# Router logits by quarters in four column groups, one copy and one turn per block, and two-block loops written out

### What is the reference?

```python
x = x + 0.5 * L0_ffn(layernorm(x))   # twice: top-1 of 8 experts, weight = softmax probability
x = x + 0.5 * L1_ffn(layernorm(x))   # twice: router of two layers, top-2 of 8 experts
x = x + 0.5 * L2_ffn(layernorm(x))   # twice: gate, up and down each routed, top-2 of 8
x = x + 0.5 * L3_ffn(layernorm(x))   # twice: top-2 of 16 routed experts and 2 shared ones

def _moe_linear(x, router_w, expert_w):          # L2; the others choose in the same way
    logits = x @ router_w.T
    vals, idx = jax.lax.top_k(logits, K)
    probs = jax.nn.softmax(vals, axis=-1)
    combine = jnp.einsum('tk,tke->te', probs, one_hot(idx))
    for e in range(n_exp):
        out = out + combine[:, e:e + 1] * (x @ expert_w[e].T)
```

### What does the change do?

The router weights are padded with zeros to 32 columns. Each layer of logits is four matmuls of 128 tokens instead of one of 512: quarter j goes to partitions 32j to 32j+31 of the bank's first 128 columns. ScalarE copies [128 x 128] instead of [8 or 16 x 512], and one transpose of [128 x 128] takes the place of four. VectorE then reads the four quarters out of 128 columns. The three `logT` tiles shrink, and their clearing at the start is gone. In `two_ahead`, which L0 and L3 use, the hardware loop over the first two blocks becomes a Python loop: their instructions are written out on TensorE, ScalarE and VectorE.

```diff
@@ class Route
+    def pe_logits(self, pe, *layers):
+
+        for i, (router, tokens) in enumerate(layers):
+            for j in range(TPB):
+                mm = pe.matmul(self.bank1[32 * j:32 * j + 32, 0:P], router, tokens(j), start=(i == 0), stop=(i == len(layers) - 1))
+        mm.then_inc(self.logits.sem, 1)
+
     def act_logits_out(self, act, n):
         act.wait_ge(self.logits.sem, self.logits.at(n))
-        src = self.bank1[0:self.W, :]
+        src = self.bank1[:, 0:P]
         if self.bias is None:
-            act.activation(self.logT[0:self.W, :], src, ACT.Copy).then_inc(self.logits_out.sem, 1)
+            act.activation(self.logT[:, :], src, ACT.Copy).then_inc(self.logits_out.sem, 1)
...
     def pe_by_token(self, pe, n):
         pe.wait_ge(self.logits_out.sem, self.logits_out.at(n))
-        for j in range(TPB):
-            mm = pe.transpose(self.bank1[:, j * P:(j + 1) * P], self.logT[:, j * P:(j + 1) * P],
-                              self.k.ident[:, :])
-        mm.then_inc(self.by_token.sem, 1)
+        pe.transpose(self.bank1[:, 0:P], self.logT[:, :], self.k.ident[:, :]).then_inc(self.by_token.sem, 1)
@@ dve_choose
-        dve.tensor_copy(self.tok[:, :, :], self.bank1[:, :].rearrange("p (j w) -> p j w", w=P)[:, :, 0:W])
+        dve.tensor_copy(self.tok[:, :, :], self.bank1[:, 0:P].rearrange("p (j w) -> p j w", j=TPB)[:, :, 0:W])
@@ def two_ahead
-    with eng.Fori(0, NB - 2) as n:
+    for n in range(NB - 2):
         block_of(n, 2)
@@ def top1_ffn (and in the same way in the other stages)
-                pe.matmul(k.bank[1][0:E, :], w["router"], xn[:, bass.ts(n, TB)],
-                          start=True, stop=True).then_inc(route.logits.sem, 1)
+                route.pe_logits(pe, (w["router"], lambda j: xn[:, bass.ds(n * TB + j * P, P)]))
@@ def top2_linear_ffn, down_prepare
-                    for c in range(C):
-                        mm = pe.matmul(k.bank[1][0:E, :], w["router_down"][:, c, :], inter[:, n % 2, c, :],
-                                       start=(c == 0), stop=(c == C - 1))
-                    mm.then_inc(down_route.logits.sem, 1)
+                    down_route.pe_logits(pe, *((w["router_down"][:, c, :], lambda j, c=c: inter[:, n % 2, c, j * P:(j + 1) * P])
+                                               for c in range(C)))
@@ def pieces
+    to_32 = lambda router: np.concatenate([router, np.zeros(router.shape[:-1] + (32 - router.shape[-1],), f)], -1)
+    by_quarter = lambda bias: np.tile(to_32(bias), TPB)[:, None]
@@ def build
-        k.logT = {n: k.sbuf(n + "_logT", [P, TB]) for n in ("route", "down_route", "wide_route")}
+        k.logT = {n: k.sbuf(n + "_logT", [P, P]) for n in ("route", "down_route", "wide_route")}
...
-                for t in k.logT.values():
-                    pool.memset(t[:, :], 0.0)
```

More of the change, by code:

```diff
@@ L210, in passed @@
         self.k.passed({n: NB for n in self.names})
+    def pe_logits(self, pe, *layers):
[3 more added lines that the diff above has]
+        mm.then_inc(self.logits.sem, 1)
     def act_logits_out(self, act, n):
         act.wait_ge(self.logits.sem, self.logits.at(n))
-        src = self.bank1[0:self.W, :]
+        src = self.bank1[:, 0:P]
         if self.bias is None:
-            act.activation(self.logT[0:self.W, :], src, ACT.Copy).then_inc(self.logits_out.sem, 1)
+            act.activation(self.logT[:, :], src, ACT.Copy).then_inc(self.logits_out.sem, 1)
         else:
-            act.activation(self.logT[0:self.W, :], src, ACT.Identity, bias=self.bias).then_inc(self.logits_out.sem, 1)
+            act.activation(self.logT[:, :], src, ACT.Identity, bias=self.bias).then_inc(self.logits_out.sem, 1)
     def pe_by_token(self, pe, n):
         pe.wait_ge(self.logits_out.sem, self.logits_out.at(n))
-        for j in range(TPB):
-            mm = pe.transpose(self.bank1[:, j * P:(j + 1) * P], self.logT[:, j * P:(j + 1) * P],
-                              self.k.ident[:, :])
-        mm.then_inc(self.by_token.sem, 1)
+        pe.transpose(self.bank1[:, 0:P], self.logT[:, :], self.k.ident[:, :]).then_inc(self.by_token.sem, 1)
     def dve_weights(self, dve, n):
@@ L354, in pe @@
             pe.wait_ge(self.r_hid.sem, self.r_hid.at(0))
-            pe.matmul(self.k.bank[1][0:8, :], self.w["rw2"], self.hidden[:, :], start=True, stop=True).then_inc(self.route.logits.sem, 1)
+            self.route.pe_logits(pe, (self.w["rw2"], lambda j: self.hidden[:, j * P:(j + 1) * P]))
         elif step == "logits":
@@ L358, in pe @@
             pe.wait_ge(self.norm.normed.sem, self.norm.normed.at(0))
-            pe.matmul(self.route.bank1[0:self.route.W, :], self.w["router_gate_up" if self.stage == "L2" else "router"],
-                      self.xn[:, 0:TB], start=True, stop=True).then_inc(self.route.logits.sem, 1)
+            self.route.pe_logits(pe, (self.w["router_gate_up" if self.stage == "L2" else "router"],
+                                      lambda j: self.xn[:, j * P:(j + 1) * P]))
         elif step == "by_token":
@@ L670, in prepare @@
                     pe.wait_ge(r_hid.sem, r_hid.at(n))
-                    pe.matmul(k.bank[1][0:E, :], w["rw2"], router_hidden[:, :],
-                              start=True, stop=True).then_inc(route.logits.sem, 1)
+                    route.pe_logits(pe, (w["rw2"], lambda j: router_hidden[:, j * P:(j + 1) * P]))
                 elif step == 4:
@@ L864, in prepare @@
                     pe.wait_ge(norm.normed.sem, norm.normed.at(n))
-                    pe.matmul(k.bank[1][0:2 * E, :], w["router_gate_up"], xn[:, bass.ts(n, TB)],
-                              start=True, stop=True).then_inc(route.logits.sem, 1)
+                    route.pe_logits(pe, (w["router_gate_up"], lambda j: xn[:, n * TB + j * P:n * TB + (j + 1) * P]))
                 elif step == 4:
@@ L3061, in pieces @@
             "expert_w": t(a["L0_ffn_expert_w"], 2, 0, 1).reshape(D, -1),
-            "router": a["L0_ffn_router_w"].T, "router_b": a["L0_ffn_router_b"][:, None],
+            "router": to_32(a["L0_ffn_router_w"].T), "router_b": by_quarter(a["L0_ffn_router_b"]),
             "expert_b": np.concatenate([a["L0_ffn_expert_b"]] * 3 + [np.zeros((P - 24, D), f)], 0),
@@ L3065, in pieces @@
         "L1": {
-            "rw1": a["L1_ffn_rw1"], "rb1": a["L1_ffn_rb1"][:, None], "rw2": a["L1_ffn_rw2"],
-            "rb2": a["L1_ffn_rb2"][:, None],
+            "rw1": a["L1_ffn_rw1"], "rb1": a["L1_ffn_rb1"][:, None], "rw2": to_32(a["L1_ffn_rw2"]),
+            "rb2": by_quarter(a["L1_ffn_rb2"]),
             "be1": t(a["L1_ffn_be1"].reshape(8, 4, P), 2, 0, 1).reshape(P, -1),
@@ L3073, in pieces @@
         "L2": {
-            "router_gate_up": np.concatenate([a["L2_ffn_router_gate"].T, a["L2_ffn_router_up"].T], 1),
-            "router_down": t(a["L2_ffn_router_down"].reshape(8, 4, P), 2, 1, 0).reshape(P, -1),
+            "router_gate_up": to_32(np.concatenate([a["L2_ffn_router_gate"].T, a["L2_ffn_router_up"].T], 1)),
+            "router_down": to_32(t(a["L2_ffn_router_down"].reshape(8, 4, P), 2, 1, 0)).reshape(P, -1),
             "gate": t(a["L2_ffn_w_gate"], 2, 0, 1).reshape(D, -1),
@@ L3080, in pieces @@
         "L3": {
-            "router": a["L3_ffn_router_w"],
+            "router": to_32(a["L3_ffn_router_w"]),
             "gate": np.concatenate([t(a["L3_ffn_wg_r"], 1, 0, 2).reshape(D, -1), t(a["L3_ffn_wg_s"], 1, 0, 2).reshape(D, -1)], 1),
@@ L3266, in build @@
         L2["down"] = L2["down"].rearrange("h (e c d) -> h e c d", c=4, d=D)
-        L2["router_down"] = L2["router_down"].rearrange("h (c e) -> h c e", e=8)
+        L2["router_down"] = L2["router_down"].rearrange("h (c e) -> h c e", e=32)
         L3 = {n: piece("L3", n) for n in where["L3"]}
```

### What does the profiler show before the change?

How to read it: one execution, slowest core, us unless ns; L and a number is a source line. 1 busy time by engine, 2 the same in 40 slices (tenths; PEclk the granted TensorE clock), 3 DMA queues, 4 the chain that set the end, 5 groups by cost and what they waited for, 6 DMA issues and landing times. The chain is left out here.

```text
span 3141.9 us, 37508 instructions
## 1 busy us (share of the span) xinstructions
PE 2899.6 (92%) x12432; PEld 1261.3 (40%) x12432; DVE 1741.3 (55%) x2910; ACT 1334.2 (42%) x2334; POOL 378.2 (12%) x410
## 2 busy tenths in 40 slices
PE   6886999997999889999999989999999889999988
PEld 2344666663444322222222234444444544444333
DVE  3566888874322588888888423233332433333455
ACT  2451111112555468888888855531111331211343
POOL 0223555540000410000000000000000000000000
PEclk8997999998999889999999999999999999999999
DMA  2134222201000121020200020000000000000000
GB/s 78 52 103 127 79 89 90 90 17 63 1 0 0 55 47 27 6 37 13 36 13 3 3 87 0 0 13 1 0 1 0 1 2 0 1 1 0 0 1 14
DMA packets 52785, 90.45 MB, mean 29 GB/s; under 512 B 9684, under 2 KB 40276, under 8 KB 49620
## 3 DMA queue, kind: packets, MB, share of 16 engines
q1 hardware_dynamic: 52652, 88.77, 9.9%
HBM read 70.20 MB, written 18.22 MB: 28 GB/s over the span
## 5 line engine op out<-in xcount | busy, mean ns | idle before, releaser
L2161 DVE TENSOR_REDUCE big<-psum 128x2 f32<-128x1024 f32 x512 | 603.8, 1220 | 77.5 <-PE psum L1990 73.5
L2123 ACT ACTIVATE probs<-psum 128x512 f32<-128x512 f32 x1024 | 553.2, 600 | 138.1 <-PE psum L2011 133.6
L2011 PE MATMUL psum<-big,k_ops 128*128 128x512 bf16 x1024 | 317.7, 387 | 8.2 <-ACT probs L2123 6.9
L682 PE MATMUL psum<-xn,big 128*128 (+1 forms) x512 | 234.9, 603 | 4.7 <-ACT probs L747 2.0
L886 PE MATMUL psum<-big 128*128 128x512 f32 x512 | 236.1, 600 | 1.2 <-DVE big L1054 1.2
L1054 DVE TENSOR_TENSOR big<-xn,psum 128x512 f32<-128x512 f32 x128 | 87.3, 686 | 268.5 <-PE psum L876 268.5
L919 PE MATMUL psum<-probs,big 128*128 128x512 f32 x512 | 230.4, 593 | 2.0 <-DVE x L1072 2.0
L791 DVE SCALAR_TENSOR_TENSOR weighted<-psum,big,weight 128x512 f32<-128x512 f32 x64 | 48.0, 751 | 331.2 <-PE psum L694 331.2
L902 PE MATMUL psum<-big 128*128 128x512 f32 x512 | 230.7, 595 | 0.0
L694 PE MATMUL psum<-probs,big 128*128 128x512 f32 x512 | 230.2, 592 | 0.0
L2011 PEld LDWEIGHTS psum<-big,k_ops 128*128 128x128 bf16 x1024 | 81.2, 97 | 334.9 <-ACT probs L2123 261.2
(11 more groups left out here) (460 smaller groups left out, 3743.7 us busy)
## 6 DMA issues: line engine op xcount, KB each, us to landing
big<-step_rows SPq DMA_DIRECT2D x16, 1024.0 KB, 4.7
qkv_chunks<-big SPq DMA_DIRECT2D x48, 256.0 KB, 2.3
big<-qkv_chunks SPq DMA_DIRECT2D x16, 768.0 KB, 4.6
big<-since_rows SPq DMA_DIRECT2D x32, 256.0 KB, 5.3
big<-in_L SPq DMA_DIRECT2D x1, 6168.0 KB, 17.5
big<-in_L SPq DMA_DIRECT2D x1, 4185.0 KB, 12.7
big<-q_parts SPq DMA_DIRECT2D x27, 128.0 KB
k_ops<-k_parts SPq DMA_DIRECT2D x9, 384.0 KB
```

Source lines behind the costliest of these rows:

```text
L682: pe.matmul(k.bank[3 + m % 3][:, :], w["we1"][:, e, c, :], xn[:, bass.ts(n, TB)], start=True, stop=True).then_inc(pre.sem, 1)
L2011: pe.matmul(k.bank[2 + m % 3][:, :], k_ops[:, g % 2, h, kt * P:(kt + 1) * P], q_ops[:, g % 2, i % QB, h, :], start=True, stop=True).then_i ...
L2123: act.activation(probs[:, kt % 2, h, :], k.bank[2 + m % 3][:, :], ACT.Exp, scale=SCALE).then_inc(expd.sem, 1)
L2161: dve.tensor_reduce(into, k.row_pair[hp].rearrange("p (h t) -> p h t", h=2), AX.X, ALU.max).then_inc(row_max.sem, 1)
```

### How fast was the old version?

| | before |
|---|---|
| median of 3 runs (range) | 3146.56 us (3139.1 to 3148.29) |
| the profiled execution: its time, its span | 3143.67 us, 3141.9 us |
| TensorE matmul busy | 2899.6 us, 92% of the span |
| VectorE busy | 1741.3 us, 55% |
| ScalarE busy | 1334.2 us, 42% |
| mean granted TensorE clock | 0.962 |

### What was expected?

It took TensorE to bound the long stages: 32 one-layer routes save 27 us and 8 down routes 19, together 46; loops 0 to 5; 42 us taken off in all, giving 3105 us, range 3085 to 3127.

### Faster or slower?

Run time went down by 1.8%.

The changed kernel took 3089.66 us (median; 3086.65 to 3092.28) against 3146.99 us before: ratio 0.9823, 95% interval 0.9802 to 0.9843, some 57 us less. The forecast was 3105 us, 3085 to 3127.

The account below looks back on a forecast made before the run.

Parts of the forecast that it names:

- The model for the new logits: Router logits on TensorE: priced from the variance's eight records by quarters in four column groups, 0.36 us a layer.
- Two terms: TensorE's savings in 32 routes of one layer, 27 us, and in 8 down routes, 19 us; together 46 us.
- A route of one layer: One layer of logits and its turn on TensorE: saves 0.52 + 0.33 = 0.85 us; 32 such routes, 27 us.
- A down route: Four layers of down-router logits and their turn: saves 4 x 0.52 + 0.33 = 2.4 us; 8 such routes, 19 us.
- the discount: Top-1 and shared stages: some shorter TensorE work meets another wait, so 42 us in all are taken off, not 46.
- The loops: Written-out loops over the first two blocks: priced at 0 to 5 us, with no row for it.
- The other side: First top-1 stage and its three like: clock falls to 0.6, 120 us more, about 3225 us; slower given 0.03.

### Why was the prediction right, and where its terms were off?

The forecast was 3105 us, 42 us less than before; the kernel took 3089.66, 57 us less.

**The main cause.** TensorE makes a router's logits in four column groups at once, and in stages where TensorE is the bound (busy for 366.41 of 377 us of the first top-2 linear stage) the time that it no longer spends comes off the end: four layers of a down router take 1.01 us instead of 3.53, a single layer 0.36 instead of 0.96, one turn 0.11 instead of four in 0.44. With the same short matmuls in one column group, hence with the wide copy and four turns, the kernel took 3146.45 us against 3146.12 before: nothing was left of the 57 us. The trace shows the groups at work together: of the eight records of a single layer, each 272 to 298 ns long, the first four start 6 to 7 ns apart in four groups, and 109 to 135 ns apart in one group, where the layer took 0.99 us and not 0.36.

The Trainium skill says in "TensorE: Matmul & The Clock Gate", Part 3 (Packing small matmuls), that matmuls in different column groups run concurrently in one array, and in "TensorEngine Tiling (Array Packing)", Theoretical Speedup, that a dimension of 32 gives up to 4 times. This case agrees: 3.61 us in one group against 1.01 in four are 3.6 times, for a single layer 0.99 against 0.36 are 2.75 times.

**The model for the new logits held.** The prediction took the price of new logits from the norm's variance, which already worked by quarters in four groups in 0.36 us. A single layer of logits measured that, and the turn 0.10 to 0.11.

**Two terms were too small, for one reason.** A layer that stands alone costs more than a layer among four in a row, in the old form (0.96 and 3.53 / 4 = 0.88 us) and in the new (0.36 and 1.01 / 4 = 0.25). The prediction took the old price from four in a row and the new one from one alone, and used both for all 40 routes. A route of one layer saves 0.60 + 0.33 = 0.93 us, not 0.85, and 32 of them 30 us, not 27. A down route saves 2.52 + 0.33 = 2.85 us, not 2.4, and eight save 22.8, not 19. With the down routers alone put back, the two linear stages took 11.4 and 11.1 us longer, 22.5 in all.

**Of the discount, a part shows.** The prediction summed 46 us and took 4 off for waits that would swallow part. Repriced, 32 routes at 0.93 and 8 at 2.85 are 52.6 us; the stages other than the gated attention lost 56.6 - 7.4 = 49.2 us, 3 us less. One stage alone can differ by 2 us between executions (the first top-2 linear stage took 390.2 us before and 392.2 with only the loops written out, which are not in it), so the 3 us alone show no wait. In the shared stages one does show: with the turn made four times again the two shared stages took 0.4 us longer where 2.6 had been priced, and the other routed stages 12.7 where 10.6 had been. In the top-1 stages ScalarE's copy stands in the chain as well. The timeline of a block of the second top-1 stage, before and after, shows its links (start us, length us, engine, line):

```profile
718.48 1.02 PE L506 MATMUL psum<-xn,w_L 128*8 x2
719.44 1.12 PE L133 MATMUL psum<-x,w_const 128*128 x2
...
721.57 0.66 ACT L218 ACTIVATE route_logT<-psum,w_L 8x512 f32<-8x512 f32 x1
...
722.29 0.66 PE L223 MATMUL psum<-w_const,route_logT 128*128 128x128 f32 x4 [0.65 <-ACT route_logT L218]
...
722.98 0.19 DVE L241 COPY route_tok<-psum 128x32 f32<-128x32 f32 x1 [1.48 <-PE psum L223]
```

```profile
707.35 0.43 PE L216 MATMUL psum<-xn,w_L 128*32 128x128 f32 x8
...
707.71 1.13 PE L133 MATMUL psum<-x,w_const 128*128 128x512 f32 x2
...
709.84 0.37 ACT L225 ACTIVATE route_logT<-psum,w_L 128x128 f32<-128x128 f32 x1
...
710.27 0.33 PE L229 MATMUL psum<-w_const,route_logT 128*128 128x128 f32 x1 [0.36 <-ACT route_logT L225]
...
710.63 0.19 DVE L245 COPY route_tok<-psum 128x32 f32<-128x32 f32 x1 [0.86 <-PE psum L229]
```

From logits to VectorE's copy 4.50 us became 3.28: 0.60 from the logits, 0.29 from ScalarE's copy, 0.33 from the turn, 1.22 in all where the prediction had 0.85. Both top-1 stages gave 9.3 us, 1.2 a route; the shared stages 5.5, 0.7 a route. Not all of it is the routers': the second top-1 stage took 84.3 us before, 82.5 with only the loops written out, 82.6 with the loops out and the quarters in one group, and 78.1 in the changed kernel. So some 1.7 us of its 6.2 go with the loops and 4.5, 1.1 a route, with the logits, by one execution of each. In the first top-1 stage the granted clock differed as well (0.88 and 0.94); there the shares stay open.

**Some 7 us lie in a stage that the change does not touch.** The gated attention, of which no line changed, took 612.4 us in the profiled execution before, 99.0 of them at half clock, and 605.0 after, 85.3 of them at half clock. The same changed program took 610.3 us there in another execution, with the granted clock at 0.75 instead of 1.00 in one stretch of 34 us. So of the 56.7 us between the two first profiles 49.2 lie in the other stages, and some 7 us go with the clock there. In seven profiled executions this stage took 612 to 613 us in the three kernels whose logits took the old time throughout, and 604 to 610 us in the four executions with logits by quarters at once, in all routers or all but the down routers. That does not make it the change's doing: the kernel before took 3136.3 to 3141.6 us in 12 of its 30 recorded runs and 3146.1 to 3149.0 in the other 18, the changed one 3084.9 to 3087.0 in five of eight and 3091.5 to 3092.3 in three, and the profiles of the three kernels with the old logits are all of executions outside their shortest runs (3143.67, 3143.88 and 3145.61 us). Between the medians of the shorter runs the two kernels differ by 54.5 us, between those of the longer ones by 55.1, so only some 2 of the 57 us come from how often the shorter runs came up. That the shorter runs of the kernel before are those with the quicker gated attention is likely and not shown: none of them was profiled. Whether the change shifts the odds was not settled.

**The loops.** The prediction allowed 0 to 5 us for writing out the loops over the first two blocks. Written out alone they gave a ratio of 0.9988 (0.9975 to 1.0001): small, and not told from nothing.

**The other side did not come.** The prediction feared that less work would let the clock of the four gappy stages fall to 0.6, 120 us worse. The granted clock of the first top-1 stage was 0.94 after against 0.88 before, and of the whole span 0.965 against 0.962.

### What carries over to other kernels?

A matmul with few output rows and many columns can be cut into four quarters of its columns, one for each column group of 32: here it then needed 0.36 us instead of 0.96 alone, and 1.01 instead of 3.53 four in a row, because the groups work at once, and what reads it gets a square tile, so one copy and one transpose replace a wide copy and four transposes. Take the price of work that stands alone from a row where it stands alone, and that of work in a row from a row of it, in the old form and in the new. Where a stage is bound by one engine without gaps, count start to next start in its timeline and multiply; where other engines take part in the chain, expect a part of the gain to fall into waits, as in the shared stages here. Before a surplus is credited to a change, look at the stages that it does not touch.

### What did the runs show of the hardware that was not expected?

- The speed-up of four groups over one grows with what follows in a row: one layer 0.36 us against 0.99 (2.75 times), four layers 1.01 us against 3.61 (3.6 times). Each further layer costs (1.01 - 0.36) / 3 = 0.22 us in four groups and (3.61 - 0.99) / 3 = 0.87 in one.
- In one column group, four matmuls of 128 columns and 32 weight columns (0.99 us) cost a little more than one of 512 columns and 8 weight columns (0.96 us).
- One program's granted clock over the same 34 us of the gated attention was 1.00 in one execution (all of it at 2.4 GHz) and 0.75 in another (half at 1.2 GHz), and that stage took 605.0 us in the one and 610.3 in the other.
